# Sixteen-head causal attention: P computed with keys on partitions instead of normalised and transposed

### Which function is being tuned?

```python
K = jnp.einsum('bpd,ihd->biph', x, W_K)
Q = jnp.einsum('bpd,ihd->biph', x, W_Q)
V = jnp.einsum('bpd,ihd->biph', x, W_V)
scores = jnp.einsum('biph,biqh->biqp', K, Q)
mask = jnp.tril(jnp.ones((q_len, q_len), dtype=bool))
scores = jnp.where(mask[None, None, :, :], scores, NEG_INF)
attn = jax.nn.softmax(scores / np.sqrt(d_head).astype(np.float32), axis=-1)
z = jnp.einsum('biph,biqp->biqh', V, attn)
z_flat = jnp.transpose(z, (0, 2, 1, 3)).reshape(b, q_len, -1)
out = jnp.einsum('bqf,df->bqd', z_flat, W_O)
```

### Which lines change?

Queries are now taken in blocks of 512, heads in groups of eight; a step `s` is one block and one group, and a unit one head of it. The scores are computed once with queries on partitions, in pieces of up to 512 keys, for the maxima alone. The negated maxima are transposed and copied to four partitions (`mT`). The scores are computed a second time with keys on partitions; a matmul with a selector of four rows (`sel`) adds the negated maximum of each query in PSUM, and exp writes P transposed. V has a 65th column of ones, so that PV, with queries on partitions, gives the row sum as well; the output is multiplied by its reciprocal and transposed once per step. The maxima of step s+1 are computed between the chunks of step s. Wo is loaded when the second scores are done, in K's place. `normal` is dropped from `Causal`, and several semaphores are shared with another stage.

```diff
+        if len(d.shape) == 4:
+            return d[:, 2 * m:2 * m + 2, 4 * (i % 4):4 * (i % 4) + 4, 0:64]
...
+        self.V = c.sb("s3_v", TT * 16 * 65, BF16, ARENA + 65536).rearrange(
+            "p (t h d) -> p t h d", t=TT, h=16)
+        self.w_off = ARENA + 98816
...
+        self.blocks = [3, 3, 2, 2, 1, 1, 0, 0]
+        self.piece0, self.chunk0 = [0], [0]
+        for b in self.blocks:
+            self.piece0.append(self.piece0[-1] + 32 * (b + 1))
+            for u in range(8):
+                self.chunk0.append(self.chunk0[-1] + 2 * (b + 1))
...
+    def pool(self, e):
+        self.prev.done(e)
+        e.memset(self.V[:, :, :, 64:65], 1.0).then_inc(self.s_one, 1)
...
+    def jobs(self, u):
+
+        return range(16 * u // 7, 16 * (u + 1) // 7) if u < 7 else range(0)
...
-        Causal.pe(self, e)
+        for j in range(16):
+            self.pe_nat(e, 0, j)
+        self.pe_max(e, 0)
+        e.wait_ge(self.s_sel, 16)
+        e.wait_ge(self.s_one, 1)
+        for s in range(8):
+            self.s_mt.wait(e, 2 * s + 2)
+            for u in range(8):
+                n = 8 * s + u
+                chunks = 2 * (self.blocks[s] + 1)
+                jobs = self.jobs(u) if s < 7 else range(0)
+                for i in range(chunks):
+                    self.pe_st(e, s, u, i)
+                    if i >= 1 and n > 0:
+                        for tl in range(4 * (i - 1) // (chunks - 1), 4 * i // (chunks - 1)):
+                            self.pe_pv(e, n - 1, tl)
+                    for j in jobs[len(jobs) * i // chunks:len(jobs) * (i + 1) // chunks]:
+                        self.pe_nat(e, s + 1, j)
+                if u == 1 and s > 0:
+                    self.pe_otr(e, s - 1)
+                if u == 6 and s < 7:
+                    self.pe_max(e, s + 1)
+        for tl in range(4):
+            self.pe_pv(e, 63, tl)
+        self.pe_otr(e, 7)
...
+        self.s_st.wait(e, self.chunk0[-1])
         e.dma_start(out=self.Wo.rearrange("p j d -> p (j d)"), in_=self.scr_o).then_inc(self.wol, 16)
...
+    def piece(self, s, j, k):
+
+        return self.piece0[s] + j * 2 * (self.blocks[s] + 1) + k
+
+    def pe_nat(self, e, s, j):
+        c, b = self.c, self.blocks[s]
+        tl, pair = j // 4, 4 * (s % 2) + j % 4
+        qt = 4 * b + tl
+        for k in range(2 * (b + 1)):
+            p = self.piece(s, j, k)
+            if p >= 2:
+                self.s_max.wait(e, p - 1)
+            ch, r = k // 2, 64 * (k % 2)
+            n = 512 if ch < b else 128 * (tl + 1)
+            bank = c.pb[p % 2]
+            i = e.matmul(bank[:, 0:n], self.Q[r:r + 64, pair, qt * 128:(qt + 1) * 128],
+                         self.K[r:r + 64, pair, ch * 512:ch * 512 + n], start=True, stop=ch < b)
+            if ch == b:
+                i = e.matmul(bank[:, n - 128:n], c.ident, c.maskc, start=False, stop=True)
+            i.then_inc(self.s_nat.sem, 1)
+
+    def pe_max(self, e, s):
+
+        c = self.c
+        self.s_mb.wait(e, 4 * s + 4)
+        self.s_oe.wait(e, 2 * (s - 1))
+        for tl in range(4):
+            sl = slice(tl * 128, (tl + 1) * 128)
+            e.transpose(c.pbf(7)[64:68, sl], self.mb[:, s % 2, tl, 0:4], c.ident)
+            i = e.transpose(c.pbf(7)[0:4, sl], self.mb[:, s % 2, tl, 4:8], c.ident)
+        i.then_inc(self.s_mtr.sem, 1)
+
+    def pe_st(self, e, s, u, i):
+        c, b, n = self.c, self.blocks[s], 8 * s + u
+        pair, par = u // 2, u % 2
+        r, r2 = 64 * par, 64 - 64 * par
+        ch = self.chunk0[n] + i
+        if ch >= 2:
+            self.s_ex.wait(e, ch - 1)
+        q0 = 256 if i == 2 * b + 1 else 0
+        for k in range(2):
+            kt = 2 * i + k
+            bank = c.pb[2 + 2 * (ch % 2) + k]
+            e.matmul(bank[:, q0:512], self.K[r:r + 64, 4 * (s % 2) + pair, kt * 128:(kt + 1) * 128],
+                     self.Q[r:r + 64, 4 * (s % 2) + pair, b * 512 + q0:(b + 1) * 512],
+                     start=True, stop=False)
+        for k in range(2):
+            kt = 2 * i + k
+            bank = c.pb[2 + 2 * (ch % 2) + k]
+            m = e.matmul(bank[:, q0:512], self.sel[r2:r2 + 4, pair, :], self.mT[r2:r2 + 4, s % 2, q0:512],
+                         start=False, stop=kt < 4 * b)
+        for k in range(2):
+            d = 2 * i + k - 4 * b
+            if d >= 0:
+                m = e.matmul(c.pb[2 + 2 * (ch % 2) + k][:, d * 128:(d + 1) * 128], c.maskc, c.ident,
+                             start=False, stop=True)
+        m.then_inc(self.s_st.sem, 1)
+
+    def pe_pv(self, e, n, tl):
+        c, s = self.c, n // 8
+        b, u = self.blocks[s], n % 8
+        h = 8 * (s % 2) + u
+        if tl == 0:
+            self.s_ex.wait(e, self.chunk0[n + 1])
+            self.s_on.wait(e, n)
+        qt = 4 * b + tl
         for kt in range(qt + 1):
-            i = e.matmul(c.pb[6 + n % 2][r:r + 64, 0:128], self.V[:, kt, h * 64:(h + 1) * 64],
-                         self.PT[:, n % 2, kt * 128:(kt + 1) * 128], start=kt == 0, stop=kt == qt)
-        i.then_inc(self.pv, 1)
-
-    def dve_out(self, e, n):
-        c, qt, h = self.c, self.qt(n), self.head(n)
-        r = 64 * (h % 2)
-        e.wait_ge(self.pv, self.p0 + n + 1)
-        e.tensor_copy(self.Q[r:r + 64, h // 2, qt * 128:(qt + 1) * 128],
-                      c.pb[6 + n % 2][r:r + 64, 0:128]).then_inc(self.po, 1)
+            i = e.matmul(c.pb[6][:, tl * 65:(tl + 1) * 65], self.PT[:, n % 2, kt, tl * 128:(tl + 1) * 128],
+                         self.V[:, kt, h, :], start=kt == 0, stop=kt == qt)
+        if tl == 3:
+            i.then_inc(self.s_pv.sem, 1)
...
+    def act(self, e):
+        c = self.c
+        for s in range(8):
+            b = self.blocks[s]
+            for u in range(8):
+                n = 8 * s + u
+                for i in range(2 * (b + 1)):
+                    ch = self.chunk0[n] + i
+                    self.s_st.wait(e, ch + 1)
+                    if i == 0 and n >= 2:
+                        self.s_pv.wait(e, n - 1)
+                    q0 = 256 if i == 2 * b + 1 else 0
+                    e.activation(self.PT[:, n % 2, 2 * i:2 * i + 2, q0:512],
+                                 c.pp[1 + ch % 2].rearrange("p (k q) -> p k q", k=2)[:, :, q0:512],
+                                 AF.Exp).then_inc(self.s_ex.sem, 1)
...
+        for j in range(16):
+            self.dve_nat(e, 0, j)
+        self.dve_max(e, 0)
+        for s in range(8):
+            for u in range(8):
+                n = 8 * s + u
+                for j in (self.jobs(u) if s < 7 else range(0)):
+                    self.dve_nat(e, s + 1, j)
+                if n > 0:
+                    self.dve_on(e, n - 1)
+                if u == 1 and s > 0:
+                    self.dve_oe(e, s - 1)
+                if u == 6 and s < 7:
+                    self.dve_max(e, s + 1)
+        self.dve_on(e, 63)
+        self.dve_oe(e, 7)
...
+    def dve_nat(self, e, s, j):
+        c, b = self.c, self.blocks[s]
+        tl, pair = j // 4, j % 4
+        for k in range(2 * (b + 1)):
+            p = self.piece(s, j, k)
+            self.s_nat.wait(e, p + 1)
+            ch, par = k // 2, k % 2
+            n = 512 if ch < b else 128 * (tl + 1)
+            col = 4 * par + pair
+            e.reduce_max(self.mx[:, s % 2, tl, ch, col:col + 1], c.pb[p % 2][:, 0:n], axis=AX.X,
+                         negate=True).then_inc(self.s_max.sem, 1)
+
+    def dve_max(self, e, s):
+        b = self.blocks[s]
+        self.s_max.wait(e, self.piece0[s + 1])
+        if s >= 2:
+            self.s_mtr.wait(e, s - 1)
+        for tl in range(4):
+            e.tensor_reduce(self.mb[:, s % 2, tl, :],
+                            self.mx[:, s % 2, tl, 0:b + 1, :].rearrange("p c h -> p h c"),
+                            axis=AX.X, op=ALU.min).then_inc(self.s_mb.sem, 1)
+        self.s_mtr.wait(e, s + 1)
+        if s >= 2:
+            self.s_st.wait(e, self.chunk0[8 * (s - 1)])
+        for r in (0, 64):
+            e.tensor_copy(self.mT[r:r + 4, s % 2, :], self.c.pbf(7)[r:r + 4, 0:512]
+                          ).then_inc(self.s_mt.sem, 1)
+
+    def dve_on(self, e, n):
+        c, s, u = self.c, n // 8, n % 8
+        self.s_pv.wait(e, n + 1)
+        if u == 0 and s >= 2:
+            self.s_otr.wait(e, 2 * (s - 1))
+        o = c.pb[6][:, 0:260].rearrange("p (t d) -> p t d", t=4)
+        r = self.r[:, n % 2, :]
+        e.reciprocal(r, o[:, :, 64]).then_inc(self.s_r.sem, 1)
+        self.s_r.wait(e, n + 1)
+        e.tensor_tensor(self.Ot[:, s % 2, :, u, :], o[:, :, 0:64],
+                        r.unsqueeze(2).broadcast_to([128, 4, 64]), ALU.mult
+                        ).then_inc(self.s_on.sem, 1)
+
+    def dve_oe(self, e, s):
+        c, b = self.c, self.blocks[s]
+        for half in range(2):
+            self.s_otr.wait(e, 2 * s + half + 1)
+            q0 = b * 512 + half * 256
+            dst = self.Q[:, 4 * (s % 2):4 * (s % 2) + 4, q0:q0 + 256].rearrange(
```

(137 more changed lines are left out.)

### Where does the old version spend its time?

How to read it: one execution, slowest core, us unless ns; L and a number is a source line. 1 busy time by engine, 2 the same in 40 slices (tenths; PEclk the granted TensorE clock), 3 DMA queues, 4 the chain that set the end, 5 groups by cost and what they waited for, 6 DMA issues and landing times.

```text
span 8499.0 us, 92084 instructions; the slowest of 8 cores (8477.8 to 8499.0 us)
## 1 busy us (share of the span) xinstructions
PE 5545.1 (65%) x30930; PEld 2928.3 (34%) x30930; DVE 3212.1 (38%) x6755; ACT 1987.8 (23%) x4696; POOL 144.7 (2%) x112
## 2 busy tenths in 40 slices
PE   0035556556556555179885555566997679889898
PEld 0012222222222222133342333444344356545664
DVE  0013333332332334422324444455223554543545
ACT  0002322332232322321123343332113210122002
POOL 0010000000000000000000000000002200000000
PEclk9986566557557556589985556667998769999799
DMA  9970001001001002444300000000442001000001
GB/s 121 117 96 15 14 25 40 14 13 51 15 14 50 14 17 88 149 126 133 104 33 1 1 1 1 1 1 9 132 136 68 16 12 38 32 20 11 28 34 60
DMA packets 220357, 393.39 MB, mean 46 GB/s; under 512 B 45920, under 2 KB 144864, under 8 KB 215264
## 3 DMA queue, kind: packets, MB, share of 16 engines
q1 hardware_dynamic: 217440, 328.45, 12.3%
q0 software_dynamic: 2464, 59.05, 6.2%
HBM read 421.34 MB, written 83.89 MB: 59 GB/s over the span
## 4 chain that ended last, share of the span: by engine, by line
PE 61%; DVE 17%; issue 9%; another core or an unknown queue 7%; ACT 3%; DMA 2%; DVEq 1%; ACTq 0%; SPq 0%; POOL 0%; POOLq 0%
PE pp L1849 8%; PE pp L437 6%; PE pp L454 5%; PE pp L662 5%; DVE s_st L764 4%; PE pp L1034 3%; PE pp L1184 3%; PE pp L692 3%; PE pp L1017 3%; PE pp L681 3%; PE pp L677 3%; DVE s_p L783 3%; PE pp L1907 3%; PE pp L887 3%
## 5 line engine op out<-in xcount | busy, mean ns | idle before, releaser
L692 PE MATMUL pp<-ident,s_p 128*128 128x128 bf16 x2048 | 259.0, 306 | 921.1 <-DVE s_p L783 921.1
L836 ACT ACTIVATE s_p<-pp,s_st 128x256 bf16<-128x256 f32 x1024 | 471.6, 473 | 1552.6 <-DVE s_st L770 1552.5
L1034 PE MATMUL pp<-ident,s_p 128*128 128x128 bf16 x2312 | 282.5, 301 | 613.0 <-DVE s_p L1107 611.6
L764 DVE TENSOR_REDUCE s_st<-pp 128x4 f32<-128x1024 f32 x256 | 313.6, 1225 | 966.1 <-PE pp L681 966.1
L1849 PE MATMUL pp<-e_w,xn 128*128 128x384 bf16 x4096 | 670.0, 327 | 1.1 <-DVE r_lg L1739 1.0
L1124 ACT ACTIVATE s_p<-pp,sm 128x1024 bf16<-128x1024 f32 (+7 forms) x408 | 350.6, 862 | 885.6 <-DVE sm L1081 580.0
L692 PEld LDWEIGHTS pp<-ident,s_p 128*128 128x128 bf16 x2048 | 198.3, 138 | 1013.6 <-issue 1013.6
L662 PE MATMUL pp<-xn,s_wq 128*128 128x512 bf16 x1024 | 432.3, 599 | 171.3 <-ACT s_q L827 165.0
L1849 PEld LDWEIGHTS pp<-e_w,xn 128*128 128x128 bf16 x4096 | 401.9, 98 | 268.6 <-issue 5.6
L437 PE MATMUL pp<-xn,f_w 128*128 128x512 bf16 x2048 | 491.0, 383 | 4.8 <-DVE f_t L470 4.8
L198 PE MATMUL pp<-ident,xt 128*128 128x128 bf16 x640 | 71.5, 293 | 641.7 <-DMA X<-xin 524.3
(11 more groups left out here) (229 smaller groups left out, 7711.8 us busy)
## 6 DMA issues: line engine op xcount, KB each, us to landing
f_w<-s2fc SPq DMA_DIRECT2D x128, 512.0 KB, 3.7
f_w<-s2pr SPq DMA_DIRECT2D x128, 512.0 KB, 3.9
s_wq<-b_s_q SPq DMA_DIRECT2D x128, 256.0 KB, 2.7
s_wo<-b_s_o SPq DMA_DIRECT2D x128, 256.0 KB, 2.8
e_w<-b_s_w SPq DMA_DIRECT2D x32, 768.0 KB, 4.3
b_s_w<-s_w POOLq DMA_DIRECT2D x3, 6144.0 KB, 325.5
tn_w<-L_ffn_w_fc SPq DMA_DIRECT2D x16, 1024.0 KB, 5.8
tn_w<-L_ffn_w_proj SPq DMA_DIRECT2D x16, 1024.0 KB, 6.3
```

Of the source, the lines that this page charges most:

```text
L692: i = e.transpose(c.pbf(4 + n % 2)[:, b * 128:(b + 1) * 128], self.P[:, n % 3, b // 2, (b % 2) * 128:(b % 2 + 1) * 128], c.ident)
L764: e.reduce_max(st[:, 0:4], c.pp[n % 2].rearrange("p (u n) -> p u n", u=4), axis=AX.X, negate=True).then_inc(self.s_nmax, 1)
L836: e.activation(self.P[:, n % 3, u, :], c.pp[n % 2][:, u * 256:(u + 1) * 256], AF.Exp, bias=st[:, 4 + u:5 + u], accum_out=st[:, 12 + u:13 + ...
L1034: i = e.transpose(c.pbf(4 + ch % 2)[:, f * 128:(f + 1) * 128], self.P[:, n % 2, k0:k0 + 128], c.ident)
```

### How long did it take before?

| | |
|---|---|
| time, median of 3 runs | 8658.8 us (8488.61 to 8668.73) |
| profiled execution, its time | 8500.55 us |
| its span on the slowest core (core 4) | 8499.0 us |
| the other cores' spans | 8477.8 to 8498.3 us |
| mean granted TensorE clock, share of full | 0.747 to 0.750 |
| PE, DVE, ACT busy over the span | 5545.1, 3212.1, 1987.8 us |
| the stage's attention, first to last instruction | about 4402 to 5837 us |

### What was expected?

Waits between engines, not throughput, bounded attention (1435 us). Second pass 280, PV 125, stalls 280, first block 25, other pieces' matmuls 55, ends 50 make 815; clock adds 100: 915, 520 less. Forecast 7980 us, range 7780 to 8220.

### Did it help?

The edit saved 2.4% of the run time.

The change makes the kernel faster: 0.9757 of the time before, 95% interval 0.9715 to 0.9799. The profiled execution took 8282.79 us against 8500.55 before; the ratio is that of 8279.89 and 8282.79 us to 8486.12 and 8488.61 us. In some executions all cores of a die are granted a lower clock, whatever the kernel; the ratio compares executions without that. The prediction was 7980 us, range 7780 to 8220, so the kernel gained less than half of what was forecast.

The account below looks back on a forecast made before the run.

Parts of the forecast that it names:

- what pauses would cost of the clock: Attention stage: PE pauses will cost some clock, adding 100 us to the 815 us at full clock.
- the price of the second pass: Attention's second score pass with maxima and mask: 622,000 columns at 0.45 ns each, 280 us at high clock.
- PV: Attention's product of P and V: 2176 matmuls streaming 65 columns, 125 us if bounded by their 128-column weights.
- ends: Attention stage: 50 us for block ends, output transposes and the late load of Wo.
- Removed work and waits: Attention: waits along each unit's chain set the stage; 2176 transposes (272 us of PE), their copies and P's normalisation go.
- PE standing behind lumps of reductions: First score pass: PE stands while VectorE reduces all but two pieces of each lump, 384 x 0.73 = 280 us.
- The strongest way to the other side: Attention: PE stays at half clock, additions at 0.9 ns a column, about 8500 us, no gain; chance within 2% 0.06, slower 0.03.

### Why was the prediction wrong?

**Main cause.** The stage's granted clock. The prediction let PE, once dense, run near 2.4 GHz and gave 100 us for what pauses would cost of the clock. PE did become dense, 88% busy, and the clock was 0.50 over all of the attention's 1232 us. The runs tie this to the array's rows that the matmuls use, not to pauses. With the waits for VectorE taken away (first score pass for one step only) PE was 98% busy and the clock still 0.50. With the second pass on all 128 rows, both the scores (64 rows in the change) and the matmuls that add the maxima (4 rows), with the same columns in the same order, the clock was 0.89 behind the first step's maxima and the stage took 849 us instead of 1232. So the lower clock cost this change about 380 us, more than the 198 that it gained in the stage. Alone, 128 rows for the maxima gave 0.61 and 1107 us, and 128 rows for the scores 0.51 and 1204. The run on full rows sums the scores of two heads, so it prices the matmuls and is no kernel to use. It also ends the alternation between groups of rows within the second pass; what share of the effect is due to that, no run shows.

The Trainium skill's page "TensorE: Matmul & The Clock Gate", section "Part 1: The HAM clock gate", says that the gate follows how busy the PE has been, and that activity releases it. If busy means the profile's busy share, this case's traces disagree: 98% busy stayed at 0.50, 79% busy on 128 rows had 0.89. The measurement decides here: by busy share alone these two runs would have stood the other way round.

**The step that failed: the price of the second pass.** The prediction priced 622,000 columns of scores, maxima and mask at 0.45 ns, 280 us, from a feed-forward stretch at clock 0.96, nearly all of whose matmuls have 128 rows. The chain of waits of the kernel after has 603 us for them at 0.50, 0.97 ns a column. That is 323 us more, as much as the whole miss of the stage (1237 measured, 915 forecast). The other terms nearly cancel: PV 3 us more, the first pass 49 more, and all the rest 92 us where 50 for ends and 100 for the clock were forecast. The 100 us were this step's own allowance for the clock, and far too small. In the run with the second pass on 128 rows the same matmuls had 315 us, so the column count and the price were right for full rows, and too low for these. The profile before gave a hint: the stage's clock was 0.56, and the prediction put this down to PE's pauses alone.

**Removed work and waits: right.** The prediction said that the chain of maximum, exp, normalisation, transposes and copy set the stage and would go. PE's busy share went from 57% to 88%, VectorE's busy time from 693 to 428 us, and ScalarE's exps took 301 us where 345 were forecast.

**PE standing behind lumps of reductions: the mechanism came, somewhat under-sized.** The prediction had PE stand while VectorE reduces a lump of up to eight pieces through two PSUM banks, 280 us at 0.73 us a piece, with 25 more for the first block and 55 for the other pieces' matmuls, 360 in all. (It calls a lump one head's pieces; in the code it is those of a pair of heads, and its count of pieces is right.) In the lumps of the kernel after, two pieces took 1.52 us, 0.76 each. The chain gives 154 us to the reductions and 255 to the first pass's matmuls, 409 together. In the run on full rows at the higher clock it gives 172 us to the reductions.

**PV: right in size, by luck.** Forecast 125 us, bounded by 128 columns of weights at the high clock; the chain has 128 us at the low clock. In the run with the second pass on 128 rows, at the higher clock, the chain gives them 8.2% of 849 us, 70 us. So the bound by the weights' 128 columns was too high, and the lower clock made up for it.

**The strongest way to the other side: the mechanism came, its size did not.** The prediction named a PE at half clock with 0.9 ns a column, and 8500 us. It added 1010 us of PE's work, 280 of stalls and 150 of ends. That clock and that price came (0.50, 0.97 ns a column), and PE's busy time was 1084 us. But PE was idle for only 148 us in the whole stage where this way had 430, so the kernel still gained 2.4%. The half clock should have had a much higher chance.

**Full price for four rows.** Left out, the matmuls with the maxima gave 283 us of the stage. They were meant for the half of the rows that the scores don't use. The Trainium skill's page "TensorEngine Tiling (Array Packing)", section "Key Properties", says that different tiles can execute in parallel. The trace agrees for the pair that opens a lump of the first pass, whose matmuls on both halves took 0.61 us together. In the second pass, ordered score, score, maxima, maxima, each pair started 0.97 us after the one before it, and no overlap shows. Whether another order would overlap them was not tried.

### What carries over to other kernels?

Before pricing a matmul by its columns, ask how many of the 128 rows it uses, and take the granted clock from a stretch with the same rows: a stretch mostly of 64-row and 4-row matmuls stayed at 1.2 GHz at 98% busy. Filling PE's pauses is worth little if what fills them leaves most of the array idle; here it was worth 198 us, where the same columns on full rows gave about 586 (1435 to 849). A helper matmul of four rows costs its full columns, and can hold the clock of the whole stage down besides: here padding its operands to 128 rows, with zeros in most and each query shifted by the mean of two heads' maxima, cost no column and gave 120 us in the quickest executions.

### What did the runs show of the hardware?

- With the matmuls of the maxima padded to 128 rows, TensorE's mean granted clock was 0.61 over the stage, with four rows and the same columns 0.50; the quickest executions took 8158 against 8280 us. All but eight rows of the moving operand hold zeros there, so as far as this run shows the padded rows need no data in them to have this effect.
- Full rows for the maxima and full rows for the scores do not add up: 125 and 28 us alone, 383 together, at clocks of 0.61, 0.51 and, over the whole stage, 0.84.
- With only 64-row scores, masks and PV left (no matmuls with the maxima) the clock was 0.51 at 83% busy (787 of 949 us), so taking the four-row matmuls away did not bring the upper level back.
